# First four input blocks loaded in halves of 64 partitions, from two DMA queues

**Profile.** How to read it: one execution, slowest core, us unless ns; L and a number is a source line. 1 busy time by engine, 2 the same in 40 slices (tenths; PEclk the granted TensorE clock), 3 DMA queues, 4 the chain that set the end, 5 groups by cost and what they waited for, 6 DMA issues and landing times.

```text
span 1245.7 us, 1278 instructions
## 1 busy us (share of the span) xinstructions
DVE 1135.5 (91%) x384; ACT 27.2 (2%) x129; POOL 8.6 (1%) x6
## 2 busy tenths in 40 slices
DVE  5999999999898898988989889898898988989984
ACT  0000000000000000000000000000000000000000
POOL 2000000000000000000000000000000000000000
DMA  9999999999999999999999999999999999999998
GB/s 403 421 437 427 435 434 437 426 436 436 435 428 435 436 431 432 434 437 429 434 434 437 426 437 435 437 426 436 436 432 430 435 436 429 435 432 438 430 435 388
DMA packets 18498, 536.93 MB, mean 431 GB/s; under 512 B 2080, under 2 KB 2112, under 8 KB 2112
## 3 DMA queue, kind: packets, MB, share of 16 engines
q1 hardware_dynamic: 9216, 268.44, 50.0%
q10 hardware_dynamic: 9280, 268.47, 49.9%
HBM read 268.47 MB, written 268.44 MB: 431 GB/s over the span
## 4 chain that ended last, share of the span: by engine, by line
another core or an unknown queue 51%; DMA 20%; DVE 15%; issue 11%; SPq 1%; DVEq 0%; ACTq 0%
DMA out_y<-x 12%; DVE products L90 9%; DMA x<-in_r_X 8%; DVE x L97 6%; SPq L60 1%; DVEq L27 0%; SPq L67 0%; DVEq L88 0%; DVEq L116 0%; ACTq L130 0%
## 5 line engine op out<-in xcount | busy, mean ns | idle before, releaser
L90 DVE SCALAR_TENSOR_TENSOR products<-x,alphas_all 128x4096 f32<-128x4096 f32 x128 | 570.1, 4454 | 93.5 <-DMA x<-in_r_X 91.3
L97 DVE SCALAR_TENSOR_TENSOR x<-x,gain,bias_all 128x4096 f32<-128x4096 f32 x128 | 568.1, 4480 | 0.0
L127 ACT ACTIVATE gain<-dot 128x1 f32<-128x1 f32 x128 | 26.0, 203 | 1191.3 <-DVE products L90 1191.3
L90 DVE DVE_READ_ACCUMULATOR products<-x,alphas_all 128x1 f32 x128 | 18.1, 141 | 0.0
L78 POOL PARTITION_BROADCAST alphas_all<-x x1 | 4.3, 4294 | 7.9 <-DMA x<-in_L_rec_alphas 7.9
L81 POOL PARTITION_BROADCAST bias_all<-x x1 | 4.3, 4297 | 0.0
L127 ACT ACT_TABLE_LOAD x1 | 1.3, 1283 | 2.0 <-issue 2.0
L159 POOL MEMSET const-bfloat16-1.0<- 128x1 bf16 x1 | 0.1, 101 | 0.0
L159 POOL MEMSET const-uint8-127<- 128x1 uint8 x1 | 0.1, 101 | 0.0
L159 POOL MEMSET const-float32-0.0<- 128x1 f32 x1 | 0.1, 98 | 0.2 <-issue 0.2
L159 POOL MEMSET const-float32-1.0<- 128x1 f32 x1 | 0.1, 98 | 0.0
## 6 DMA issues: line engine op xcount, KB each, us to landing
x<-in_r_X SPq DMA_DIRECT2D x64, 4096.0 KB, 28.1
out_y<-x ACTq DMA_DIRECT2D x64, 4096.0 KB, 50.2
x<-in_L_rec_alphas ACTq DMA_DIRECT2D x1, 16.0 KB, 7.5
x<-in_L_rec_bias ACTq DMA_DIRECT2D x1, 16.0 KB, 9.9
```

The lines of the kernel that those rows point to most:

```text
L90: nc.vector.scalar_tensor_tensor(products[:], x[s][:, j * D:(j + 1) * D], 1.0, alphas_all[:], ALU.mult, ALU.mult, accum_out=dot[:, k:k + 1 ...
L97: nc.vector.scalar_tensor_tensor(row, row, gain[:, k:k + 1], bias_all[:], ALU.mult, ALU.add).then_inc(scaled, 1)
L127: nc.scalar.activation(gain[:, k:k + 1], dot[:, k:k + 1], ACT.Copy, bias=1.0).then_inc(gain_ready, 1)
```

**Timings so far.**

| what | value |
|---|---|
| time, median of 3 (lowest to highest) | 1247.15 us (1247.1 to 1248.13) |
| profiled execution: its time, its span | 1247.54 us, 1245.7 us |
| busy: DVE, ACT, POOL | 1135.5, 27.2, 8.6 us |
| DVE idle before L90, waiting for x from the input | 91.3 us |
| DMA: bytes, mean rate over the span | 536.93 MB, 431 GB/s |
| load of x, issue to landing (median of 64) | 28.1 us |
| store of a block, issue to landing (median of 64) | 50.2 us |

**Reference program.**

```
X: (16384, 4096) float32, alphas: (4096,), bias: (4096,)
xa  = X @ alphas              # one dot product per row of X
val = X * xa[:, None]
y   = val + bias + X          # = X * (1 + xa) + bias
```

**Modification.** The loads of blocks 0 to 3 are each cut into two DMAs of 64 partitions (2 MB). SP issues the four lower halves; ScalarE issues the four upper halves, right behind the loads of alphas and bias and ahead of everything else it does. The load of block 4 stays on SP and behind the spreads, but also goes as two halves. Since each first load now adds 32 to its semaphore instead of 16, VectorE's waits on loads are all raised by 16. Last, ScalarE's closing waits for the stores are put in another order. Loops, stores, later loads and all arithmetic are as before.

```diff
+    LOWER, UPPER = slice(0, P // 2), slice(P // 2, P)
...
             for s in range(STAGE):
-                load(s, s)
+                sp.dma_start(x[s][LOWER, :], x_blocks[s][LOWER, :]).then_inc(x_loaded[s], 16)
             sp.wait_ge(alphas_spread, 1)
             sp.wait_ge(bias_spread, 1)
-            load(STAGE, STAGE)
+            for q in (LOWER, UPPER):
+                sp.dma_start(x[STAGE][q, :], x_blocks[STAGE][q, :]).then_inc(x_loaded[STAGE], 16)
...
-            dve.wait_ge(x_loaded[0], 16)
+            dve.wait_ge(x_loaded[0], 32)
             dve.wait_ge(alphas_spread, 1)
             rows(0, 0, fresh=True)
             for s in range(1, SLOTS):
-                dve.wait_ge(x_loaded[s], 16)
+                dve.wait_ge(x_loaded[s], 32)
                 rows(s * R, s)
...
-                    dve.wait_ge(x_loaded[s], r * 16 + 16)
+                    dve.wait_ge(x_loaded[s], r * 16 + 32)
...
-                dve.wait_ge(x_loaded[s], ROUNDS * 16 + 16)
+                dve.wait_ge(x_loaded[s], ROUNDS * 16 + 32)
...
             act.dma_start(staged[:, :, 1, :], bias_dram).then_inc(bias_staged, 16)
+            for s in range(STAGE):
+                act.dma_start(x[s][UPPER, :], x_blocks[s][UPPER, :]).then_inc(x_loaded[s], 16)
...
-            for s in range(SLOTS):
-                act.wait_ge(x_stored[s], (ROUNDS + (1 if s < TAIL else 0)) * 16)
+            for s in range(TAIL, SLOTS):
+                act.wait_ge(x_stored[s], ROUNDS * 16)
+            for s in range(TAIL):
+                act.wait_ge(x_stored[s], (ROUNDS + 1) * 16)
```

**Outcome.** Change in run time: +3.7%.

The changed kernel takes 1293.9 us (median of 5 runs, 1292.24 to 1295.34) against 1247.31 us before (median of 5, 1247.1 to 1248.13): 1.037 times the time, 95% interval 1.0358 to 1.0382. That is 46.6 us slower, far outside the predicted range.

A forecast was written before the change was run, and what follows sets the result against it. The prediction took the kernel to be bound by its DMA engines throughout, at about 432 GB/s. With 0 us at the end, plus or minus 1 us at the start and 0 in the loop, it forecast 1247.0 us, range 1245.0 to 1249.2.

The forecast's parts named there:

- the term for the start: Start, first loads of x: two queues share the engines, block 0 there at 13 to 15 us; 0, plus or minus 1 us.
- A third: ScalarE's queue at the start: the first store, issued at 34.37 us before, stands behind about 5 us of upper halves.
- strongest case against itself: First 40 us: transfers to 64 partitions run 10% slower than to 128, 4 us, giving 1251 us; chance of slower 0.16.
- The 91.3 us: VectorE's later waits for loads, 91.3 us in all, so even 1 us more at the start isn't on the path.
- The end: After the last load: stores run on 13.5 us past VectorE, with 3.8 us of other stores waiting as reserve; 0 us.

The follow-up runs named there:

- run 10: Not a run: words from "transfers to 64 partitions run 10% slower", the prediction's case of 4 us over the first 40 us.

**Why the prediction was wrong.**

The prediction was 1247.0 us, no change; the kernel took 1293.9 us, 46.6 us more than before.

**The main cause.** A transfer that stays on one side of partition 64 moves at about half the rate of one that spans all 128, and the kernel is bound by DMA throughout, so the time that this loses is on the path. The changed kernel moved 211 GB/s in its first 50 us and 244 in the next 50, where the kernel before moved 408 and 432; the missing 19.6 MB are 45 us at 433 GB/s, of a difference of 45.7 us between the spans. With the same ten DMAs of 2 MB on the same two queues, but each half cut by row and spanning all partitions, the kernel took 1247.9 us. With blocks cut into partitions 32 to 95, 0 to 31 and 96 to 127 it took 1269.9 us: the middle pieces moved at 419 GB/s, the outer ones at 213 to 216. So it is where the partitions lie that sets the rate, not the number of queues, of DMAs or of partitions, nor a piece's size.

The Trainium skill's page "SBUF — State Buffer", section "Door 1: The DMA port swizzle (why `[64,N]` ≈ `[32,N]`)", states that partitions 0 to 63 reach only eight of sixteen ports, no more than 0 to 31 do, with about 218 GB/s at most, and that bit 6 of the partition number chooses between the two ports of a cluster. The trace agrees: pieces of 32 partitions moved at 213 to 216 GB/s and halves of 64, one after another, at 188 to 210, while partitions 32 to 95, which hold both values of that bit, moved at 419. That the ports are the reason is the page's account; the runs show the rates.

**The step that failed** is the term for the start, put at 0, plus or minus 1 us: a second queue adds no bandwidth, and the two queues share the engines, so that the halves together load as fast as whole blocks did. That a second queue adds nothing is right. The rest took it for granted that a transfer's rate doesn't depend on which partitions it goes to: the 432 GB/s was read from transfers to 128 partitions and carried over to 64. It made the two halves, under way together, look like one whole transfer. They aren't: from 10 to 40 us the changed kernel moved 211, 226 and 210 GB/s with lower and upper halves from two queues, and with the same halves one after another on one queue it moved 188, 210 and 210, 6% less. The same page, under "Can I just issue two DMAs to hit both halves?", has such a pair at only 6% over one; by that rule, the trace agrees.

The same step had block 0 there at 13 to 15 us; it was there at 33.06 us. Of this the rate is only a part. ScalarE's upper half stood behind the two rows, the second of which was in only at 9.4 us even at the full rate: with halves by row block 0 was there at 18.95 us. This second error cost nothing, as that kernel took 1247.9 us.

A third went with it: the first store was to stand behind about 5 us of upper halves. It was issued at 50.91 us, and the last upper half ahead of it was in at 89.7 us by the landing records; from 50 to 90 us the kernel moved 210 to 249 GB/s. With the store free to pass (all halves on the other queue) the rate was 275 to 338 GB/s from 40 to 100 us.

**The other side was named but mis-sized.** The prediction's strongest case against itself was that transfers to 64 partitions run 10% slower over 40 us, worth 4 us. It was the right mechanism. The rate fell by half, not by 10%, and a halved rate also doubles how long the stretch lasts: at 216 GB/s the 20.97 MB of the five blocks need about 97 us in place of 48.5. The estimate stayed at four blocks as well, where block 4 goes in halves too. By bytes the loss is 48.5 us; 46.6 were measured. The parts fit: with block 4 put back whole the kernel took 1288.1 us, 40.3 us over the kernel before, where bytes give 38.8; and block 4 in halves, which runs in part beside whole stores, cost 5.8 us inside the changed kernel and 3 to 6 us by itself (1253.8 us, ratio 1.0025 to 1.005), not 9.7.

**What was right.** The kernel is bound by its DMA engines: the missing bytes, divided by the full rate, are the lost time (45 us of 45.7). Issuing the upper halves behind the two rows was no cost in itself. A late start of VectorE costs nothing: with the three-piece cut it started at 34.42 us and the kernel took 1269.9 us, against 33.06 us and 1293.9 us. The 91.3 us that the prediction had VectorE wait for loads later include its first wait of 13.7 us, so 77.6 us were left; the conclusion stands. The end behaved as foreseen: about 14 us from VectorE's last instruction to the last data, 13.5 before.

**Open.** Two other cuts lost more than their halved bytes account for: all halves on SP's queue took 1379.0 us, and blocks 0 and 1 alone in halves on both queues 1306.7 us, where bytes give at most 1296 and 1267. In the trace of the first the loop, which has only whole transfers, ran at 395 GB/s at last, with two of the 16 parts of each load about 13 and 24 us behind the other fourteen. Why parts fall behind there and stay behind was not found. It plays no part in the 46.6 us: the changed kernel's loop ran at 433 GB/s, and the parts of each of its loads landed within 3 us.

**What to carry to other kernels.**

A rate read from transfers to all 128 partitions holds only for those: before cutting a load by partitions in a kernel bound by DMA, price each piece by where its partitions lie. Cut along the free dimension instead, so that each piece goes to all 128 partitions; here that cost nothing. A DMA share near 1.0 doesn't mean that the engines deliver: read the GB/s beside it, and divide missing bytes by the full rate to get the loss.

**What the runs showed of the hardware that was not expected.**

- Partitions 32 to 95 in one transfer moved at 419 GB/s; 0 to 31 and 96 to 127 in turn at 213 to 216 GB/s.
- A 32 KB packet took 2.35 us instead of 1.21 while halves were loaded, with the DMA share at 0.96 to 1.01.
- A different start can spoil the whole rest: with all halves on one queue, an unchanged loop of whole transfers ran at 432 GB/s from 140 to 200 us, then slower, at last at 395, and loads took 42.2 us to land instead of 28.1. From 800 us on two of the 16 parts of each load came about 13 and 24 us late, the other fourteen within about 1 us.
